# Mixture-of-experts down products with the weights stationary: gates multiplied in ahead of the product, sum over experts kept in PSUM

## The diff under test

`expert_down` now takes W2 as weights and moves the 512 hidden columns of a block, so the result has channels on the partitions. It is accumulated over all experts in one PSUM bank for each block (4 to 7). Since a gate now belongs to a column and not to a partition, it is multiplied in earlier: GpSimd multiplies the silu output by a block of gates that is the same on all partitions. These blocks come from a DMA: the gates are transposed on TensorE, copied by ScalarE, written to DRAM, and read back for each expert on all 128 partitions. `split_expert` is cut into its three instructions, which stand between GpSimd's gate products. After the last expert ScalarE copies each sum, TensorE transposes it, and VectorE adds it to `x` in one instruction for each block. VectorE's four adds for each expert and block are gone.

```diff
+            def load_gates(e, s):
+                sp.dma_start(pr[:, 2 * s:2 * s + 2, :, :].rearrange("p j a q -> p (j a q)"),
+                             gates[bass.ds(e, 1)].rearrange("o t -> (o t)").partition_broadcast(P)
+                             ).then_inc(share_gate[s], 16)
+
             load_expert(0, 0)
             load_expert(1, 1)
+            sp.wait_ge(gates_copied, 1)
+            sp.dma_start(gates.rearrange("e (i p) -> (e i) p", p=P), gate_rows[:, :]).then_inc(gates_out, 16)
+            sp.wait_ge(gates_out, 16)
+            load_gates(0, 0)
+            load_gates(1, 1)
             with sp.Fori(1, EXPERTS // 2) as ep:
                 for s in range(2):
-                    sp.wait_ge(down_psum, ep * (2 * NB) - NB * (1 - s))
+                    sp.wait_ge(down_psum, ep * (2 * NB) - NB * (1 - s) + FREE["down_psum"])
                     sp.wait_ge(ew_split, ep * 2 + s - 1)
                     load_expert(ep * 2 + s, s)
+                    sp.wait_ge(gated, ep * (2 * UP) - UP * (1 - s) + FREE["gated"])
+                    load_gates(ep * 2 + s, s)
...
+            def gate_expert(e, s, loads_before, split_next=None):
+                for n in range(UP):
+                    if n == 0:
+                        pool.wait_ge(share_gate[s], loads_before * 16 + 16)
+                    pool.wait_ge(act1_ready, e * UP + n + 1 + FREE["act1_ready"])
+                    pool.wait_ge(hid_ready, e * UP + n - 1 + FREE["hid_ready"])
+                    nc.gpsimd.tensor_tensor(gated1[:, n % 2, :], act1[:, n % 2, :], gate_block(s, n // 2),
+                                            ALU.mult).then_inc(gated, 1)
+                    if split_next is not None and n in (1, 3, 5):
+                        split_expert(e + 1, 1 - s, split_next, n // 2)
...
+            gate_expert(0, 0, 0)
+            with pool.Fori(0, EXPERTS // 2 - 1) as k:
+                gate_expert(k * 2 + 1, 1, k, k + 1)
+                gate_expert(k * 2 + 2, 0, k + 1, k + 1)
+            gate_expert(EXPERTS - 1, 1, EXPERTS // 2 - 1)
...
+            def hidden(e, n):
+                dve.wait_ge(gt_psum, e * UP + n + 1)
+                dve.wait_ge(gated, e * UP + n + 1 + FREE["gated"])
+                dve.wait_ge(down_psum, e * NB + n // 2 - 1 + FREE["down_psum"])
+                V.tensor_tensor(hidT[:, (n // 2) % 2, n % 2, :], ps[:, 2 * (n % 2) + 1, :], gated1[:, n % 2, :],
+                                ALU.mult).then_inc(hid_ready, 1)
...
+            def expert_down(e, b, s, first=False, last=False):
                 n = e * NB + b
                 pe.wait_ge(hid_ready, n * 2 + 2 + FREE["hid_ready"])
-                pe.wait_ge(down_added, n - 1 + FREE["down_added"])
+                for j in range(HID // P):
+                    done = mm(bank(4 + b), ew2[:, s, j, :], hidT[:, b % 2, j, :], start=(first and j == 0),
+                              stop=(last and j == HID // P - 1), skip_group_check=True)
+                done.then_inc(down_psum, 1)
+
+            def turn_expert_sum(b):
+                pe.wait_ge(moe_copied, b + 1)
                 for t in range(TPB):
-                    for j in range(HID // P):
-                        last = mm(ps[:, 4 + b % 2, t * P:(t + 1) * P], hidT[:, b % 2, j, t * P:(t + 1) * P],
-                                  ew2[:, s, j, :], start=(j == 0), stop=(j == HID // P - 1))
-                last.then_inc(down_psum, 1)
+                    last = nc.tensor.transpose(ps[:, 4 + b, t * P:(t + 1) * P], moeT[:, b % 2, t * P:(t + 1) * P],
+                                               ident[:, :])
+                last.then_inc(moe_turned, 1)
...
-                        if j == 0 and n > 0:
-                            expert_down(e, b - 1, s)
-                        elif n == 0 and not (first and s == 0):
-                            expert_down(e - 1, NB - 1, 1 - s)
+                        if j == 1 and b > 0:
+                            expert_down(e, b - 1, s, first and s == 0, last and s == 1)
+                        elif n == 1 and not (first and s == 0):
+                            expert_down(e - 1, NB - 1, 1 - s, first and s == 1)
+                        if last and s == 1 and n in (4, 6):
+                            turn_expert_sum(n // 2 - 2)
```

More of the change, by code:

```diff
@@ L41 @@
 QW = 32
-FREE = {"y_ready": 2, "act1_ready": 2, "hid_ready": 2, "down_added": 3, "ff_ready": 4, "fo_added": 2,
+FREE = {"y_ready": 2, "act1_ready": 2, "gated": 2, "hid_ready": 2, "down_psum": 2, "ff_ready": 4, "fo_added": 2,
         "m_psum": 16}
@@ L164, in build @@
         ffT = sb("ffT", [P, 2, FF // P, BT])
+        gated1, moeT = acc[:, 0, :, :], acc[:, 1, :, :]
+        gate_rows = den
+        gate_by_e = rden[:, :].rearrange("p (e t) -> p e t", e=EXPERTS)
         ps = ctx.enter_context(nc.psum_tensor("ps", [P, 8, BT], F32))
@@ L172, in build @@
         small16 = ps[:, SM, :].bitcast(F16)
+        gates = nc.dram_tensor("gates", [EXPERTS, T], F32, kind="Internal").ap()
         inverses = nc.dram_tensor("inverses", [PAIRS, 2, BT], F32, kind="Internal").ap()
@@ L182, in build @@
          x_added, gate_psum, shift_ready, gate_exp, xhigh_ready, xlow_ready, ew_step, ew_split, up_psum,
-         gt_psum, act1_ready, hid_ready, down_psum, down_added, kp_psum, kh_ready, kl_ready, vp_psum, v_ready,
+         gt_psum, act1_ready, gated, hid_ready, down_psum, moe_copied, moe_turned,
+         down_added, gates_ready, gates_psum, gates_copied, gates_out, kp_psum, kh_ready, kl_ready, vp_psum, v_ready,
          bo_added, q_psum, qh_ready, ql_ready, st_ready, p_ready, pv_done, pool_acc, mx_ready, mx_free,
@@ L191, in build @@
             qo_sbuf a_psum a_masked a_ready m_psum m_ready y_psum y_ready proj_psum x_added gate_psum
-            shift_ready gate_exp xhigh_ready xlow_ready ew_step ew_split up_psum gt_psum act1_ready hid_ready
-            down_psum down_added kp_psum kh_ready kl_ready vp_psum v_ready bo_added q_psum qh_ready ql_ready
+            shift_ready gate_exp xhigh_ready xlow_ready ew_step ew_split up_psum gt_psum act1_ready gated hid_ready
+            down_psum moe_copied moe_turned down_added gates_ready gates_psum gates_copied gates_out kp_psum kh_ready kl_ready vp_psum v_ready bo_added q_psum qh_ready ql_ready
             st_ready p_ready pv_done pool_acc mx_ready mx_free rowmax_ready tr_ready t2_ready o_copied o_added
@@ L199, in build @@
         ew_in = [sem(f"ew_in{b}") for b in range(2)]
+        share_gate = [sem(f"share_gate{b}") for b in range(2)]
         q_doubled = [sem(f"q_doubled{b}") for b in range(2)]
@@ L238, in head_rows, with gate_block @@
             return slice(DK * (c % 2), DK * (c % 2) + DK)
+        def gate_block(s, b):
+            return pr[:, 2 * s + b // 2, b % 2, :]
         def pieces(i):
@@ L414, in _, with split_expert @@
                 rsqrt_rows(2, b)
[L416 to L420, removed]
+            def split_expert(e, s, turn, part, first=False):
                 shape = [P, 2, HID]
[L422 to L429, removed]
@@ L431, in _ @@
-            split_expert(0, 0, 0, True)
+                if part == 0:
+                    pool.wait_ge(ew_in[s], turn * 48 + 48)
+                    if not first:
+                        pool.wait_ge(gt_psum, (e - 1) * UP)
+                    nc.gpsimd.tensor_tensor(ew13[:, s, :, :], ew13[:, s, :, :],
+                                            wscale[:, :].unsqueeze(2).broadcast_to(shape), ALU.mult).then_inc(ew_step, 1)
+                elif part == 1:
+                    pool.wait_ge(ew_step, e * 2 + 1)
+                    nc.gpsimd.tensor_tensor(whigh[:, s, :, :], ew13[:, s, :, :],
+                                            zero[:, :].unsqueeze(2).broadcast_to(shape), ALU.add).then_inc(ew_step, 1)
+                else:
+                    pool.wait_ge(ew_step, e * 2 + 2)
+                    nc.gpsimd.tensor_tensor(wlow[:, s, :, :], ew13[:, s, :, :], whigh[:, s, :, :],
+                                            ALU.subtract).then_inc(ew_split, 1)
@@ L432, in _ @@
+            for part in range(3):
+                split_expert(0, 0, 0, part, True)
             for b in range(NB):
@@ L436, in _ @@
                                         ALU.subtract).then_inc(xlow_ready, 1)
[L437 to L440, removed]
+            for part in range(3):
+                split_expert(1, 1, 0, part, True)
+            gate_expert(0, 0, 0)
[3 more added lines that the diff above has]
+            gate_expert(EXPERTS - 1, 1, EXPERTS // 2 - 1)
             for b in range(NB):
@@ L494, in _ @@
             act.sem_inc(act1_ready, FREE["act1_ready"])
+            act.sem_inc(gated, FREE["gated"])
             act.sem_inc(ff_ready, FREE["ff_ready"])
@@ L535, in _, with silu, save_expert_sum @@
             nc.scalar.activation(probs[:, :, :], probs[:, :, :], ACT.Exp).then_inc(gate_exp, 1)
-            with act.Fori(0, EXPERTS) as e:
-                for n in range(UP):
[L538 to L542, removed]
```

(81 more changed lines are left out.)

## The program it belongs to

```python
E, K, D, H = (8, 2, 128, 256)
scores = jax.nn.softmax(x @ gate_w.T, axis=-1)
top_scores, sel = jax.lax.top_k(scores, K)
...
h = jax.nn.silu(jax.lax.ragged_dot(x_sorted, w1, gs)) * jax.lax.ragged_dot(x_sorted, w3, gs)
return jax.lax.ragged_dot(h, w2, gs)
...
weighted = y * scores_sorted[:, None]
out = jnp.zeros((N, D), x.dtype).at[tok_sorted].add(weighted)
```

## The kernel as it stood

| what | value |
|---|---|
| time, median of 3 runs | 1821.89 us (1820.57 to 1823.72) |
| profiled execution, its own time | 1822.8 us |
| span of the profiled execution | 1821.1 us |
| TensorE matmul busy over the span | 1705.3 us (94%) |
| VectorE busy | 1140.5 us (63%) |
| GpSimd busy | 1274.7 us (70%) |
| ScalarE busy | 719.0 us (39%) |
| first and last start of a down product | 316.0 and 457.1 us |
| down products, matmul records and busy time | 512 records, 64.4 us |

### Profiler output for the unedited kernel

The page is one execution under the profiler, slowest core; times in us unless marked ns, Lnnn a source line. Parts: engine busy times, 40 slices in busy tenths (PEclk is TensorE's granted clock), DMA queues, the critical chain, the costliest instruction groups (busy, mean ns, idle before and its releaser), DMA issues.

```text
span 1821.1 us, 27500 instructions
## 1 busy us (share of the span) xinstructions
PE 1705.3 (94%) x9592; PEld 798.1 (44%) x9592; DVE 1140.5 (63%) x1614; ACT 719.0 (39%) x916; POOL 1274.7 (70%) x628
## 2 busy tenths in 40 slices
PE   4899996999599999999999999999999999999987
PEld 2799995666233333333333333333333333333334
DVE  5994556556566566656665665666566566566661
ACT  3000002333254544544444544454445454445532
POOL 5885333111288888878877887887788788788880
PEclk8999997999699999999999999999999999999989
DMA  2001000000000010001001000100100010010001
GB/s 70 35 19 35 28 24 18 18 26 9 3 7 4 4 27 4 7 4 27 4 4 29 4 5 6 27 4 4 29 4 4 7 27 4 4 27 3 4 1 47
DMA packets 22706, 28.03 MB, mean 15 GB/s; under 512 B 4144, under 2 KB 16688, under 8 KB 22576
## 3 DMA queue, kind: packets, MB, share of 16 engines
q1 hardware_dynamic: 22144, 26.17, 5.3%
q10 hardware_dynamic: 432, 0.21, 0.0%
HBM read 17.85 MB, written 4.33 MB: 12 GB/s over the span
## 4 chain that ended last, share of the span: by engine, by line
PE 75%; DVE 16%; issue 7%; ACT 1%; POOL 1%; DMA 1%; DVEq 0%; SPq 0%; POOLq 0%; ACTq 0%
PE ps L1206 20%; PE ps L1171 11%; PE ps L1175 10%; PE ps L1188 8%; DVE cmax L855 5%; PE ps L1116 3%; PE ps L1215 2%; PE ps L1019 2%; PE ps L1060 2%; PE ps L1052 2%; DVE qlm L868 2%; PE ps L1069 2%; PE ps L1223 2%; PE ps L1237 2%; DVE osum L896 2%
## 5 line engine op out<-in xcount | busy, mean ns | idle before, releaser
L467 POOL TENSOR_TENSOR acc<-acc,pr 128x1024 f32<-128x1024 f32 x384 | 912.2, 2375 | 170.2 <-ACT pr L572 144.9
L855 DVE TENSOR_REDUCE cmax<-ps 128x1 f32<-128x1024 f32 x512 | 626.4, 1223 | 461.9 <-PE ps L1188 460.0
L572 ACT ACTIVATE pr<-ps 128x1024 f32<-128x1024 f32 x512 | 496.6, 1021 | 574.6 <-PE ps L1175 569.0
L1206 PE MATMUL ps<-pr,vt 128*64 128x512 f32 x2048 | 495.7, 604 | 13.2 <-DVE osum L876 13.2
L1171 PE MATMUL ps<-qhh,khl 128*128 128x512 f16 x1024 | 393.3, 384 | 5.6 <-issue 5.6
L1175 PE MATMUL ps<-qlm,kh 65*128 65x512 f16 x1024 | 391.2, 382 | 0.0
L1206 PEld LDWEIGHTS ps<-pr,vt 128*64 128x64 f32 x2048 | 129.5, 136 | 212.9 <-issue 175.1
L1188 PE MATMUL ps<-khh,qhh 64*128 64x512 f16 x1024 | 201.9, 391 | 22.2 <-DVE cmax L855 19.0
L467 POOL TENSOR_TENSOR acc<-pr 128x1024 f32<-128x1024 f32 x64 | 150.4, 2350 | 58.8 <-ACT pr L572 57.9
L1188 PEld LDWEIGHTS ps<-khh,qhh 64*128 64x128 f16 x1024 | 49.7, 93 | 314.2 <-DVE cmax L855 181.2
L1171 PEld LDWEIGHTS ps<-qhh,khl 128*128 128x128 f16 x1024 | 100.3, 98 | 158.3 <-issue 66.4
(11 more groups left out here) (161 smaller groups left out, 1865.2 us busy)
## 6 DMA issues: line engine op xcount, KB each, us to landing
share<-inverses SPq DMA_DIRECT2D x16, 512.0 KB, 5.9
qhh<-qhh SPq DMA_DIRECT2D x64, 64.0 KB, 1.9
scratch<-ukk SPq DMA_DIRECT2D x4, 768.0 KB, 4.5
sub<-scratch SPq DMA_DIRECT2D x32, 96.0 KB, 2.3
ew<-in_ew SPq DMA_DIRECT2D x24, 128.0 KB, 2.2
x<-in_x SPq DMA_DIRECT2D x4, 256.0 KB, 5.1
out<-x SPq DMA_DIRECT2D x4, 256.0 KB, 2.2
wq<-in_wq SPq DMA_DIRECT2D x1, 512.0 KB, 5.3
```

Source lines behind the costliest of these rows:

```text
L467: nc.gpsimd.tensor_tensor(acc[:, c % 2, :, :], first, pr[:, j, :, :], ALU.add).then_inc(pool_acc, 1)
L572: nc.scalar.activation(pr[:, j, :, :], ps[:, 2 * (j % 2):2 * (j % 2) + 2, :], ACT.Exp).then_inc(p_ready, 1)
L855: V.tensor_reduce(cmax[:, c % 2, i // 2, i % 2:i % 2 + 1], ps[:, MX:MX + 2, :].rearrange("p b c -> p (b c)"), AX.X, ALU.max).then_inc(mx_f ...
L1206: last = mm(ps[DK * a:DK * (a + 1), OB, :], vt[:, t, :], pr[:, t // 2, a, :], start=(t < 2), stop=(t >= KT - 2))
```

## A guess before measuring

TensorE was taken to set the pace in the expert part. Added costs of 11 + 9 + 2.5 us less a gain of 4 us made 18.5 us more, so 1840 us, range 1829 to 1850 us.

## Timing with the edit

New time over old: 1.0125, so slower.

| | before | after |
|---|---|---|
| time, median | 1821.26 us (4 runs, 1820.57 to 1823.72) | 1844.41 us (4 runs, 1843.41 to 1845.44) |
| ratio to before | | 1.0125, 95% interval 1.0107 to 1.0142 |
| span of the profiled execution | 1821.1 us | 1841.0 us |
| first up product to first hidden product | 10.19 us | 18.07 us |
| first to last hidden product | 140.61 us | 151.50 us |

The kernel became 23.15 us slower (1844.41 - 1821.26). The last four rows are differences of start times in the two profiled executions. They put 7.88 us into the start of the expert part, 10.89 us into its middle and 3.81 us into its end, 22.6 us together. The two spans differ by less, 19.9 us: the first up product stands at 303.79 us before and at 301.81 us after, in code that the change did not touch, and the rest after the expert part was 0.7 us shorter.

What follows compares the result with a forecast made beforehand.

Steps and rivals of the forecast that it cites:

- TensorE sets the pace: Expert part: TensorE is busy 17.93 of 18.00 us, VectorE 9.85, so removing VectorE's adds changes nothing there.
- Turning the down products round: Expert blocks: TensorE's down work stays about 1.8 us a block; fewer drains and smoother expert changes gain 4 us in all.
- The start: Before the first hidden product: transpose, copy, DRAM write, 1 MB broadcast and GpSimd product add about 11 us.
- The reloads: Expert loop: GpSimd's wait for weights precedes step 2's gate product; hidden product some 1.5 us late in six experts, 9 us.
- The end: After the last down product: a 0.60 us copy, transposes and an add for the last two blocks, 2.5 us, an estimate.
- The strongest way to the other side: Down products: 512 moving columns hide loads and drains, 0.5 us or more a block; with 8 us before them, about 1812 us.

## Afterwards

### Why the prediction was right, and where a term was off

The kernel took 23.15 us more (1844.41 us against 1821.26); 1840 us had been forecast, 18.5 us more, with a range of 1829 to 1850 us. **The main cause is a wait that moved into the path: GpSimd works through its instructions in order, and its wait for the next expert's weights came to stand ahead of a gate product that TensorE needs.** In each of six experts GpSimd stood 3.7 to 4.3 us in that wait, with the silu output for the product ready, and TensorE paused 1.6 to 2.2 us. With only the three splitting instructions moved behind later steps the kernel took 1832.1 us, 12.3 us of the 23.15. The way of the gates through DRAM cost most of the rest (with constant gates for the first expert alone 1837.8 us, 6.6 us less), and the order of the last transposes 2.6 us (1841.9 us with that order alone changed; 2.2 us by start times between two kernels that both had the last down product at full clock). With all three edits together the time was 1823.6 us, 1.0007 of the kernel before. Below, the start is the stretch from the first up product to the first hidden product, the middle goes from there to the last hidden product, and the end from there to the last block's transposes of the normalised rows.

- *TensorE sets the pace, so taking work from VectorE gains nothing.* Right but for one place. VectorE fell from 9.85 to 4.55 busy us in 18, and inside an expert nothing became faster by it. At the change of experts VectorE's adds had stood ahead of hidden products that TensorE waited for, about 0.35 us at each of seven changes.
- *Turning the down products round leaves TensorE's work as it was; 4 us gained in all from drains and a smoother change of experts.* Right in kind, and 2.9 us net: with the splitting instructions behind later steps the middle took 137.74 us against 140.61. The gain by itself was 4.3 us over the 28 blocks between the third block of the first expert and that of the last (120.6 us against 124.9): 2.4 us at the changes of expert, the rest because blocks inside an expert follow each other every 4.31 us instead of 4.37. Against it stand the transposes of the first two sums in the last expert, 0.43 us each, which had been put at nothing, and 0.6 us in the first expert.
- *The start: 11 us for transpose, copy, write, broadcast and first gate product.* The mechanism was right, the size was not: 7.9 us. The write landed in 1.5 us where 2 had been taken, and the first product began 4.35 us after the broadcast was issued where 5.9 had been taken; the landing times of other shapes, taken over whole, were too long. Beside 2, 5.9 and 1.1 us for the product, 2 of the 11 us were left for transpose and copy, which took 0.9 us. The Trainium skill, "DMA: Bandwidth & Descriptors", section "Anatomy of one DMA — SWDGE (gpsimd) path", fits a DMA that GpSimd issues as 2.0 us plus its bytes at 436 GB/s. As an estimate that gives 4.4 us for 1,024 KB, which the 4.35 us here agree with, and 2.15 us for 64 KB, where the trace shows 1.5; here SyncE issued both, and the median of the eight broadcasts was 5.4 us, so the measurement decides.
- *The reloads: a hidden product about 1.5 us late in six experts, 9 us.* The mechanism was right, and the term was too small: the six pauses were 1.59 to 2.21 us, 11.1 us in all; TensorE's clock fell behind one of them and cost a further 1.7 us; and a block with a pause of 1.70 us took 1.86 us longer than its neighbours (6.17 us against 4.31), which is about 1 us over six. That accounts for the 13.8 us by which the middle differs between the changed kernel and the one with the splits behind later steps (151.50 - 137.74); by the medians, removing the wait gave 12.3 us. In two further executions with the same six waits the clock did not fall behind any, and the six blocks took 11.2 and 11.5 us more than their neighbours; so 11.2 to 12.1 us belong to the wait with its restart, and the fall of the clock is not in every execution. Three things had been left out: a load issue that comes late in some experts (0.4 us in expert 2), the restart, and the clock.
- *The end: 2.5 us, an estimate.* 3.8 us in the trace, where the clock was at 1.2 GHz from 473.5 to 476.9 us, and 2.9 us (12.23 against 9.33) in the execution with the later splits, where it stayed at 2.4 GHz until 469.0 us, 9.2 us after the last hidden product. Not foreseen was that block 2's transposes wait behind a down product which itself waits 2.47 us.
- *The strongest way to the other side: weight loads and drains hidden by 512 moving columns, 0.5 us or more gained a block.* It did not occur: the gain was 0.06 us a block inside an expert and 0.15 us on average with the changes of expert.

The sum came out near partly because errors cancelled. By the start times, the start had been put 3.1 us too high, and three terms too favourable by 7.2 us: 4.8 for the reloads (13.8 against 9), 1.3 for the end, 1.1 for the gain. 18.5 - 3.1 + 7.2 is the 22.6 us of the traces.

### What to carry to other kernels

Before work is given to an idle engine, list the waits in that engine's queue, not only its busy time: a wait that harmed nobody (14 to 29 us at a time in the kernel before) becomes a pause of TensorE when an instruction of the loop stands behind it, even if only 4 us of it are left. If work must go there, put what waits for a load behind the loop's instructions that run while the load is under way; here the move by one or two steps was worth 12.3 us with the same work done. And turning a matmul round so that more columns move gains little where the weight loads were already hidden, while an operand that then has to be spread over all partitions brings its own latency, which only the first use pays.

### What the runs showed that was not expected

**VectorE and GpSimd took turns.** In the kernel with all three edits, beside GpSimd's products (both operands in SBUF), VectorE's 128x1024 multiply (L861) and add (L863) with both operands in SBUF took 2.17 us each instead of 1.22, and the products about 1.85 us each instead of 1.27. The times fit strict turns: first product 309.08 to 310.35, L861 from there to 311.6 (it ends at 311.67), second product to 312.8 (it ends at 312.79), L863 to 314.0 (313.87). That fit is worked out from starts and ends, not tried by itself. The Trainium skill, "SBUF — State Buffer", section "Who interferes with whom", says that a VectorE instruction with two SBUF inputs contends with a GpSimd instruction that reads SBUF, that the port pair they share is an exclusive lock, and that issue order decides who blocks; the fit above agrees. VectorE's hidden products, with one operand in PSUM, kept to 0.685 to 0.693 us through the whole loop although GpSimd worked beside them, as that section also has it for at most one SBUF input.

**The clock fell after one pause and not after others of about that length.** In the changed kernel it fell 1.1 us after the end of a pause of 2.21 us, with TensorE at full clock before it (granted clock 0.73 and 0.64 over the 2.3 and 3.0 us behind the pause), and not after one of 2.16 us. In the three executions that have the six reload pauses this happened once in 18. The length of the pause does not decide it alone: before the last down product TensorE paused 2.47 us in the changed kernel, and the clock fell 1.4 us after the restart; with the splitting instructions behind later steps the same pause, also 2.47 us with full clock before it, was followed by 8.5 us at full clock.
